# Sparse experts, first and last layer: the second part of tokens takes the places that the first part left free

## The chip, the core and the metric

One core of one Trainium2 chip runs the whole program in one launch. The time is the device time of that core in microseconds, the median of several executions. TensorE is called PE here, its weight loads PEld, VectorE DVE, ScalarE ACT, GpSimd POOL, and SyncE SP.

## The reference, cut to what matters

Four layers follow each other. Each adds an attention block (16 or 8 heads, sequences of 64 tokens) and then a feed-forward block to `x`, which is 64 x 64 tokens of 128 numbers. Two of the feed-forward blocks are the ones that the change touches:

```python
# first layer: two of eight experts per token (silu, 128 -> 512 -> 128)
k_probs, k_idx = jax.lax.top_k(jax.nn.softmax(xf @ router_w.T), 2)
h = jax.nn.silu(jnp.einsum('ech,ehf->ecf', buf, w1))      # buf: rows gathered by expert
out_buf = jnp.einsum('ecf,efh->ech', h, w2)
combined = jnp.sum(pair_out.reshape(N, K, H) * k_probs[..., None], axis=1)

# last layer: the nearest of eight centroids per token (gated, 128 -> 2x256 -> 128)
ids = jnp.argmin(_dist2(xn, centroids), axis=-1)
for e in range(N_EXPERTS):
    a, g = jnp.split(xn @ up_w[e], 2, axis=-1)
    out = jnp.where((ids == e)[..., None], (a * jax.nn.silu(g)) @ down_w[e], out)
return out + skip
```

The third layer has a plain linear block (F2), the second another layer of sparse experts with a fixed capacity (F1). Neither is restructured.

## The kernel before

The 4,096 tokens are 32 tiles of 128 (`NT = 32`), paired into 16 pairs. The stages run in this order: attention A0, experts F0, attention A1, experts F1, attention A2, the linear block F2 (interleaved), attention A3, experts F3. F0 and F3 are the sparse blocks of the change.

**How a sparse block works.** A router gives every row an expert. The rows are sorted by expert into slots: a slot is 128 rows that all go through the weights of one expert. POOL writes the rows of a tile to their places in a buffer in HBM (`F0_xbuf`, `F3_xbuf`) with an indirect DMA (`pool_scatter`, L2738; 128 rows of 512 B in F0, of 1,028 B in F3). SP fetches groups of up to four slots back (L366). PE turns a group (`pe_turn`, L1022), multiplies each slot by its expert's weights up (L640 in F0, L1135 in F3) and down (L649, L1155), with ACT and DVE between. An expert that has 300 rows takes three slots, the last of them partly empty. F0 reads its results back with indirect gathers (L2549) and F3 scatters them straight to the output (L2790).

**Two parts.** The routing of all tokens is known only at the end of the attention stage. So the tokens are split: `PARTS` puts 14 tiles in the first part and 18 in the second for F0 (`HALF`), and `PARTS3` puts 16 and 16 for F3 (`HALF3`). The first part is sorted and scattered while attention still runs (tables `AHEAD0`, `EARLY0`, `EARLY3`: at which step of the attention loop POOL issues which scatters). Its slots are then computed while the second part is scattered. Each part is sorted by itself, so each part needs up to seven slots beyond its number of full ones: `SLOTS` is 2 x 14 + 7 = 35 and 2 x 18 + 7 = 43, together `NS` = 78; `SLOTS3` is 23 and 23, together `NS3` = 46. The loops run over all of these slots, filled or not.

**What orders the work.** Each engine has its own program, written by hand, and runs it in order. `dve_route` and `dve_route3` compute for part `h` the place of each row (`idxS`) and the expert of each slot (`etF[h]`). In F0, `pool_choices` issues the 36 scatters of the second part. Each waits for the slot six before it to be multiplied up (`f_up`), and one or two short memsets follow it (`pool_pause`, L2741). In F3, `pool_nearest` issues 16 scatters, the last ten each followed by a pause. SP's `fetch` waits for the whole part (`scat[h]`) and then for the ring of four groups. `pool_choices` also gathers the results of the first 14 tiles while the last slots are computed, and DVE adds them up (`dve_combine`).

## Time and profile before

| | us |
|---|---|
| median of 3 runs | 1335.94 |
| lowest and highest | 1332.85 and 1340.6 |
| the profiled execution's own time | 1343.11 |
| its span, first to last instruction | 1341.3 |

The profiled execution is 7 us above the median. What lies outside its span is 1.8 us. A line of the profile gives the start in us, the duration, the engine, the source line and the operation; a bracket at the end is the idle time of that engine just before, and what ended it. "remote" and "issue" stand for a wait whose cause the profile doesn't show.

### The profile page before, as it was taken

What the parts mean: (1) busy time and instruction counts of PE and PEld (TensorE: products, weight loads), DVE (VectorE), ACT (ScalarE), POOL (GpSimd) and SP (SyncE); (2) the same over time, 40 slices, a digit from 0 to 9 for tenths busy, and PEclk for the clock granted to TensorE, in tenths of its full rate; (3) what the DMA queues carried; (4) which work ended last, traced back from release to release, by engine and by line L of the source; (5) the groups of instructions that cost most, each with busy time, mean ns of one, the idle gap of its engine ahead of it and who ended that gap; (6) DMA issues with size and microseconds to landing.
All of it is one profiled execution on the core that took longest, in us unless ns stands there. A gap on an engine that the chain in (4) does not pass through costs nothing.

```text
span 1341.3 us, 31777 instructions
## 1 busy us (share of the span) xinstructions
PE 1132.5 (84%) x11911; PEld 901.6 (67%) x11911; DVE 887.1 (66%) x2202; ACT 786.7 (59%) x1651; POOL 788.2 (59%) x864
## 2 busy tenths in 40 slices
PE   5999886899997877775898799887789999988795
PEld 4777665899984555554687577666657778766463
...
DMA packets 94104, 83.55 MB, mean 62 GB/s; under 512 B 12760, under 2 KB 83037, under 8 KB 93825
## 3 DMA queue, kind: packets, MB, share of 16 engines
...
q14 instruction: 54, 0.43, 0.1%
...
## 4 chain that ended last, share of the span: by engine, by line
PE 47%; DVE 22%; issue 10%; ACT 9%; POOL 6%; another core or an unknown queue 5%; DMA 1%; SPq 0%; POOLq 0%; DVEq 0%; ACTq 0%
PE bP L649 5%; PE bS L732 4%; PE bS L640 3%; PE b L758 3%; DVE mx L1914 3%; PE bS L886 2%; PE bP L745 2%; POOL F_xbuf L2738 2%; ACT uni L1237 2%; DVE uni L1910 2%; PE bP L895 2%; PE b L906 2%; PE b L640 2%; PE bS L1135 2%
## 5 line engine op out<-in xcount | busy, mean ns | idle before, releaser
L2599 POOL TENSOR_TENSOR uni<-uni,mx 128x1024 f32<-128x1024 f32 x96 | 182.6, 1902 | 154.0 <-DVE mx L1914 106.6
L2738 POOL DMA_INDIRECT F_xbuf<-rows,idxS x128 | 128.4, 1003 | 60.2 <-issue 21.4
L758 PE MATMUL b<-Vall,uni 128*64 128x18 f32 x3072 | 113.4, 217 | 42.8 <-ACT uni L1280 33.0
L758 PEld LDWEIGHTS b<-Vall,uni 128*64 128x64 f32 x3072 | 108.1, 147 | 55.7 <-issue 32.5
L2549 POOL DMA_INDIRECT gb<-F_ybuf,idxG x104 | 105.5, 1014 | 66.0 <-PE b L640 24.8
L732 PE MATMUL bS<-uni,Qx 64*64 64x256 f32 x1536 | 119.0, 429 | 13.7 <-ACT uni L1237 8.8
L745 PE MATMUL bP<-k_ident,uni 128*128 128x128 f32 x768 | 116.3, 301 | 5.7 <-ACT uni L1274 5.7
L1274 ACT ACTIVATE uni<-uni 128x1024 f32<-128x1024 f32 x96 | 101.5, 1057 | 29.2 <-POOL uni L2599 28.8
L1280 ACT ACTIVATE uni<-bP 128x512 f32<-128x512 f32 x192 | 105.6, 594 | 17.9 <-PE bP L745 11.7
L745 PEld LDWEIGHTS bP<-k_ident,uni 128*128 128x128 f32 x768 | 97.5, 155 | 15.6 <-ACT uni L1274 12.8
L732 PEld LDWEIGHTS bS<-uni,Qx 64*64 64x64 f32 x1536 | 54.1, 145 | 58.7 <-issue 26.8
L1819 DVE COPY uni<-bP 128x512 f32<-128x512 f32 (+1 forms) x20 | 13.6, 678 | 120.8 <-PE bP L649 110.2
L649 PE MATMUL bP<-big,uni 128*128 x624 | 83.6, 276 | 1.1 <-issue 0.9
L1914 DVE TENSOR_REDUCE mx<-uni 128x16 f32<-128x1024 f32 x64 | 78.1, 1220 | 2.2
L649 PEld LDWEIGHTS bP<-big,uni 128*128 128x128 f32 x624 | 76.1, 192 | 2.7 <-issue 2.7
L2790 POOL DMA_INDIRECT out_dram<-uni,idxT x46 | 45.2, 983 | 33.8 <-DVE uni L2502 17.8
L1384 ACT ACTIVATE uni<-Qx,km 128x256 f32<-128x256 f32 x128 | 54.4, 502 | 6.3 <-PE bS L886 3.8
L640 PE MATMUL bS<-uni 128*128 128x128 f32 x416 | 57.2, 281 | 0.5 <-issue 0.3
L1896 DVE SCALAR_TENSOR_TENSOR uni<-uni 128x1024 f32<-128x1024 f32 x32 | 39.7, 1242 | 23.3 <-ACT uni L1255 20.8
L1255 ACT ACTIVATE uni<-bS 128x1024 f32<-128x1024 f32 x32 | 32.5, 1015 | 36.2 <-PE bS L732 36.1
L640 PEld LDWEIGHTS bS<-uni 128*128 128x128 f32 x416 | 52.2, 197 | 0.9 <-issue 0.7
L1352 ACT ACTIVATE uni<-big 128x512 f32 x78 | 49.2, 630 | 4.9 <-issue 2.2
...
## 6 DMA issues: line engine op xcount, KB each, us to landing
...
uni<-F_xbuf SPq DMA_DIRECT2D x18, 256.0 KB
F_ybuf<-uni SPq DMA_DIRECT2D x18, 256.0 KB
uni<-ctx_dram SPq DMA_DIRECT2D x32, 128.0 KB
...
```

Of the source, the lines that this page charges most:

```text
L640: ins = T.matmul(HB3[c % 3][:, 128 * j:128 * j + 128], hT_of(c)[1][:, 128 * j:128 * j + 128], x_, start=True, stop=True)
L649: ins = T.matmul(YB[g % 2][:, 128 * k_:128 * k_ + 128], hT_of(c)[0][:, 128 * j:128 * j + 128], big2[:, bass.ds(expert[c] * 512 + 128 * j, ...
L732: ins = T.matmul(o, pQx[v % 2][e][rows_, 128 * i + 64 * b:128 * i + 64 * b + 64], kx[rows_, :, tk], start=kind != 1, stop=kind != 1 or e == 1)
L745: ins = T.transpose(bP[:, 128 * c:128 * c + 128], pS[t % 3][:, 128 * c:128 * c + 128], ident[:, :])
L758: ins = T.matmul(b7[64 * b:64 * b + 64, 144 * i + 18 * c:144 * i + 18 * c + 18], pPT[t % 2][:, 128 * c + 64 * b:128 * c + 64 * b + 64], pV ...
L1274: S.activation(pS[t % 3], pS[t % 3], ACT.Exp, scale=(1.0, -(8 ** -0.5) / SMALL, 1.0)[kind]).then_inc(*b_ex.up)
L1280: S.activation(pPT[t % 2][:, 512 * h:512 * h + 512], bP[:, 512 * h:512 * h + 512], ACT.Copy).then_inc(*gone.up)
L1384: ins = S.activation(kx[:, n, :], src, ACT.Copy, scale=km4[:, n:n + 1])
L1914: V.tensor_reduce(m_, s3, AX_X, ALU.max).then_inc(*b_mx.up)
L2549: G.indirect_dma_start(gb[n], None, rows_, bass.IndirectOffsetOnAxis(ap=idxG[:, t, c:c + 1], axis=0)).then_inc(*gathered[n].up)
L2599: g.raises(G.tensor_tensor(s3, s3, mx3[t % 3][:, :].unsqueeze(2).to_broadcast([128, 16, 64]), ALU.subtract), b_sb, L, t)
L2738: G.indirect_dma_start(SP[L][0], bass.IndirectOffsetOnAxis(ap=idxS[:, t, c:c + 1], axis=0), rows3[:, t, :] if L == "F3" else XA[:, t, :], ...
```

## The change

The first part now consists of 16 tiles in F0 (32 choices of 128 rows) and of 20 tiles in F3. Of each expert's rows only the full slots come first. The partly filled slot of each expert is laid behind all of them, in the region of the second part, and the second part's rows first fill these open places before they start slots of their own. So the two parts together need only one set of seven extra slots: 64 + 7 = 71 in F0 and 32 + 7 = 39 in F3. The first part alone has 25 slots (2 x 16 - 7) in F0 and 13 (20 - 7) in F3, the second 46 and 26.

For this, DVE gets new steps (`dve_open`, `dve_lanes`, `dve_left`, `dve_experts`). The scatters of the second part lose their pauses and, in F0, their waits on `f_up`. The first group of the second part is no longer turned ahead in F0 but just before its first slot. The early scatters move to later steps of the attention loops. The results of the first 14 tiles (`AGAIN0`) may be gathered only after slot 39 (`DONE0`), where before it was slot 35.

```diff
-HALF = 14
+HALF = 16
-SLOTS = [2 * (b - a) + 7 for a, b in PARTS]
-NS = sum(SLOTS)
+NS = 2 * NT + 7
+SLOTS = [2 * HALF - 7, NS - 2 * HALF + 7]
+DONE0 = 2 * HALF + 7
+AGAIN0 = 14
-HALF3 = 16
+HALF3 = 20
-SLOTS3 = [b - a + 7 for a, b in PARTS3]
-NS3 = sum(SLOTS3)
+NS3 = NT + 7
+SLOTS3 = [HALF3 - 7, NS3 - HALF3 + 7]
...
             for g in range(NGF):
-                if g + 3 < NGF:
+                if g + 3 < NGF and g + 3 != GA:
                     fetch(g + 3)
                 sp_store(q, L, g, *GROUPS[g])
+                if g + 3 == GA:
+                    fetch(GA)
...
-        AHEAD0 = {26: (0, 1), 27: (1, 3)}
-        EARLY0 = {27: (3, 6), 28: (6, 9), 29: (9, 12), 30: (12, 15), 32: (15, 22), 34: (22, 25), 36: (25, 2 * HALF)}
-        EARLY3 = {29: (0, 5), 30: (5, 8), 31: (8, 10), 32: (10, 12), 33: (12, 14), 34: (14, 15), 35: (15, HALF3)}
+        AHEAD0 = {28: (0, 1), 29: (1, 3)}
+        EARLY0 = {29: (3, 6), 30: (6, 9), 31: (9, 12), 32: (12, 22), 34: (22, 27), 36: (27, 2 * HALF)}
+        EARLY3 = {33: (0, 6), 34: (6, 10), 35: (10, 13), 36: (13, 16), 37: (16, 18), 38: (18, HALF3)}
...
-                    if i == GROUPS[g][0] + 1 and g + 1 < NGF:
+                    if i == SLOTS[0]:
+                        turn(GA)
+                    if i == GROUPS[g][0] + 1 and g + 1 < NGF and g + 1 != GA:
                         turn(g + 1)
...
+            else:
+                yield go(V.tensor_tensor, cum[0][:, 8:16], count, opened[:, 0:8], ALU.subtract)
+                yield go(V.tensor_scalar, cum[0][:, 8:16], cum[0][:, 8:16], 1.0 / 128.0, 0.5 - 1.0 / 256.0, ALU.mult, ALU.add)
+                yield go(V.tensor_scalar, cum[1][:, 8:16], cum[0][:, 8:16], MAGIC, MAGIC, ALU.add, ALU.subtract)
+                yield go(V.tensor_scalar, cum[1][:, 8:16], cum[1][:, 8:16], 0.0, None, ALU.max)
+                yield go(V.tensor_tensor_scan, cum[0][:, 8:16], ones[:, 0:8], cum[1][:, 8:16], 0.0, ALU.mult, ALU.add)
+                yield go(V.scalar_tensor_tensor, last, cum[0][:, 7:15], -1.0, sm("revi"), ALU.add, ALU.add)
+                yield go(V.tensor_scalar, last, last, 128.0, None, ALU.mult)
...
+            yield go(V.tensor_tensor, of_lane(over_), along(full), of_lane(ranks), ALU.is_le)
+            yield go(V.tensor_tensor, of_lane(over_), of_lane(over_), along(rts[:, 56:64]), ALU.mult)
+            yield go(V.tensor_tensor, of_lane(to), of_lane(ranks), along(at_), ALU.add)
+            yield go(V.tensor_tensor, to, to, over_, ALU.add)
...
             for t in range(HALF, NT):
                 for c in range(2):
-                    k = 2 * (t - HALF) + c
-                    g.wait_ge(f_up, L, k - 6)
                     pool_scatter(g, L, t, c, 1)
-                    for i in range(2 if k < 8 else 1):
-                        pool_pause(g)
...
-            for t in range(HALF):
-                g.wait_ge(f_up, L, SLOTS[0] + 4 + 2 * t)
+            for t in range(AGAIN0):
+                g.wait_ge(f_up, L, DONE0 + 4 + 2 * t)
                 pool_gather(g, L, "A1", t)
...
             for t in range(HALF3, NT):
                 pool_scatter(g, L, t, 0, 1)
-                if t >= HALF3 + 6:
-                    pool_pause(g)
```

The order of POOL's instructions changes at three places. The first is the end of A0 and the start of F0. `L2599` (now `L2657`) subtracts the row maxima of one attention tile, `L2611` (now `L2669`) is the reciprocal root for one pair of tiles, and the DMAs are scatters. Before:

```order
L2599 TENSOR_TENSOR uni<-uni,mx_0 128x1024
L2738 DMA F_xbuf<-rows,idxS 18176x128 x3
L2599 TENSOR_TENSOR uni<-uni,mx_1 128x1024
L2611 TENSOR_TENSOR fm<-fmq,k_small 128x2
L2738 DMA F_xbuf<-rows,idxS 18176x128 x7
L2611 TENSOR_TENSOR fm<-fmq,k_small 128x2
L2738 DMA F_xbuf<-rows,idxS 18176x128 x3
L2611 TENSOR_TENSOR fm<-fmq,k_small 128x2
L2738 DMA F_xbuf<-rows,idxS 18176x128 x4
L104 MEMSET still 128x256 x2
L2738 DMA F_xbuf<-rows,idxS 18176x128
```

After, on the same engine from the same tile on (the x37 are five early scatters and the 32 of the second part):

```order
L2657 TENSOR_TENSOR uni<-uni,mx_0 128x1024
L2796 DMA F_xbuf<-rows,idxS 17408x128 x3
L2657 TENSOR_TENSOR uni<-uni,mx_1 128x1024
L2796 DMA F_xbuf<-rows,idxS 17408x128 x3
L2669 TENSOR_TENSOR fm<-fmq,k_small 128x2
L2796 DMA F_xbuf<-rows,idxS 17408x128 x10
L2669 TENSOR_TENSOR fm<-fmq,k_small 128x2
L2796 DMA F_xbuf<-rows,idxS 17408x128 x5
L2669 TENSOR_TENSOR fm<-fmq,k_small 128x2
L2796 DMA F_xbuf<-rows,idxS 17408x128 x37
```

Behind the last attention tile there were 13 early scatters and are now 23, and the 36 spaced ones of the second part are 32 in a row.

The second place is POOL at the end of A3. `L2711` (now `L2769`) scales the rows of a pair for F3, `L2705` (now `L2763`) and `L2662` (now `L2720`) are reciprocal roots of two different norms. Before, from the pair with number 12 on:

```order
L2711 TENSOR_TENSOR rows<-rows,R 128x2x128
L2738 DMA F_xbuf<-rows,idxS 5888x257 x2
L2705 TENSOR_TENSOR fm<-fm,k_small 128x4
L2662 TENSOR_TENSOR ln_0<-ln_0,k_small 128x2
L2738 DMA F_xbuf<-rows,idxS 5888x257
L2711 TENSOR_TENSOR rows<-rows,R 128x2x128
L2738 DMA F_xbuf<-rows,idxS 5888x257
L2705 TENSOR_TENSOR fm<-fm,k_small 128x4
L2662 TENSOR_TENSOR ln_1<-ln_1,k_small 128x2
L2711 TENSOR_TENSOR rows<-rows,R 128x2x128
L2705 TENSOR_TENSOR fm<-fm,k_small 128x4
L2711 TENSOR_TENSOR rows<-rows,R 128x2x128
```

After, from the same pair on:

```order
L2769 TENSOR_TENSOR rows<-rows,R 128x2x128
L2796 DMA F_xbuf<-rows,idxS 4992x257 x6
L2763 TENSOR_TENSOR fm<-fm,k_small 128x4
L2720 TENSOR_TENSOR ln_0<-ln_0,k_small 128x2
L2796 DMA F_xbuf<-rows,idxS 4992x257 x4
L2769 TENSOR_TENSOR rows<-rows,R 128x2x128
L2796 DMA F_xbuf<-rows,idxS 4992x257 x3
L2763 TENSOR_TENSOR fm<-fm,k_small 128x4
L2720 TENSOR_TENSOR ln_1<-ln_1,k_small 128x2
L2796 DMA F_xbuf<-rows,idxS 4992x257 x3
L2769 TENSOR_TENSOR rows<-rows,R 128x2x128
L2796 DMA F_xbuf<-rows,idxS 4992x257 x2
```

All 20 early scatters of F3 now stand behind pair 12, where before four of 16 did. Behind the last row shown follow a root, two more scatters, the last pair, and the 12 scatters of the second part in a row.

The third place is PE in F0, where the second part's first slot begins. Turning a group (`L1030`, before `L1022`) now stands directly ahead of the slot that uses it:

```order
L670 TENSOR_LOAD etF1 [waits n_tab]
L670 ISA x2
L1030 MATMUL b0<-k_ident,uni 128x128 [waits fetched3]
L1030 MATMUL b0<-k_ident,uni 128x128 x3
L646 MATMUL bS<-uni 128x128 [waits f_wc,f_ec]
```

`f_ec` is ACT's copy of the turned group. Before, the group was turned two slots ahead, so that this copy was done when PE came to it.

## Rows read from the trace of the kernel before

**Rows 1.** Windows by stage: us, each engine's busy time, PE clock, DMA share.

```profile
core 0: us, PE busy (x) PEld busy (x) DVE busy (x) ACT busy (x) POOL busy (x), PEclk, DMA share, GB/s
232.00:396.00 164.00, 156.36 (x1331) 153.33 (x1332) 38.51 (x102) 109.70 (x181) 77.97 (x111) 0.96 0.32 89
985.00:1224.00 239.00, 224.42 (x2617) 177.31 (x2610) 204.14 (x587) 172.81 (x429) 150.38 (x208) 0.95 0.06 18
1224.00:1322.00 98.00, 82.61 (x399) 53.05 (x399) 39.65 (x109) 32.04 (x85) 54.41 (x63) 0.90 0.28 84
```

**Rows 2.** Timeline, PE in F0: turns of groups, one per four slots.

```profile
250.73 0.60 PE L1022 MATMUL b<-k_ident,uni 128*128 128x128 f32 x4
...
258.31 0.60 PE L1022 MATMUL b<-k_ident,uni 128*128 128x128 f32 x4
...
278.67 0.60 PE L1022 MATMUL b<-k_ident,uni 128*128 128x128 f32 x4
...
286.25 0.60 PE L1022 MATMUL b<-k_ident,uni 128*128 128x128 f32 x4
...
293.83 0.60 PE L1022 MATMUL b<-k_ident,uni 128*128 128x128 f32 x4
```

**Rows 3.** Chain of work that ended last, about where F0's second part begins.

```profile
303.08 2.98 DMA F_xbuf<-rows,idxS
306.06 0.02 issue
306.07 3.11 DMA uni<-F_xbuf
309.18 0.04 issue
309.23 0.66 PE b L1022 x4
```

**Rows 4.** Timeline, POOL at the end of A0 and start of F0; PE's first turn.

```profile
214.10 0.96 POOL L2738 DMA_INDIRECT F_xbuf<-rows,idxS  x1 [0.30 <-issue]
...
215.36 0.96 POOL L2738 DMA_INDIRECT F_xbuf<-rows,idxS  x1 [0.30 <-issue]
...
228.09 0.73 POOL L2611 TENSOR_TENSOR fm<-fmq,k_small 128x2 f32<-128x2 f32 x1
...
231.61 0.95 POOL L2738 DMA_INDIRECT F_xbuf<-rows,idxS  x1 [0.30 <-issue]
...
238.62 1.06 PE L1022 MATMUL b<-k_ident,uni 128*128 128x128 f32 x4
...
243.19 1.02 POOL L2738 DMA_INDIRECT F_xbuf<-rows,idxS  x1 [10.62 <-DVE idxS L1784]
```

**Rows 5.** Windows of F0 by the spacing of the scatters: 1.82, 1.46 and about 1.8 us.

```profile
243.00:258.00 15.00, 15.00 (x124) 15.00 (x123) 2.24 (x7) 11.54 (x19) 13.05 (x25) 0.90 0.24 71
258.00:274.00 16.00, 14.29 (x105) 12.18 (x103) 1.50 (x4) 8.19 (x14) 13.99 (x22) 1.00 0.26 78
```

**Rows 6.** Timeline, POOL near the end of F0: the first root of A1.

```profile
387.43 0.72 POOL L2575 TENSOR_TENSOR lnp<-lnq,k_small 128x2 f32<-128x2 f32 x1 [13.52 <-DVE lnq L1866]
```

**Rows 7.** Timeline, end of A3: POOL, then PE's first turn of F3.

```profile
1180.16 1.12 POOL L2738 DMA_INDIRECT F_xbuf<-rows,idxS  x1 [0.17 <-issue]
...
1205.84 0.74 POOL L2711 TENSOR_TENSOR rows<-rows,R 128x256 f32<-128x256 f32 x1
...
1220.81 1.01 POOL L2705 TENSOR_TENSOR fm<-fm,k_small 128x4 f32<-128x4 f32 x1 [1.43 <-DVE fm L2141]
1223.08 0.64 POOL L2711 TENSOR_TENSOR rows<-rows,R 128x256 f32<-128x256 f32 x1 [1.26 <-ACT rows L1417]
...
1224.26 1.06 PE L1022 MATMUL b<-k_ident,uni 128*128 128x128 f32 x4
```

**Rows 8.** Timeline, start of F3: second part's places, slots 9 and 13, a late ACT.

```profile
1232.72 0.17 DVE L2239 CAST idxS<-rt 128x16 uint32<-128x16 f32 x1
...
1242.91 1.02 PE L1135 MATMUL b<-big,uni 128*128 x2
...
1244.64 0.38 ACT L1560 ACTIVATE uni<-bS 128x256 f32<-128x256 f32 x1 [5.31 <-PE b L1135]
...
1265.47 1.58 PE L1135 MATMUL bS<-big,uni 128*128 x2
```

**Rows 9.** Timeline, steady part and end of F3.

```profile
1306.56 0.60 PE L1022 MATMUL b<-k_ident,uni 128*128 128x128 f32 x4
...
1313.10 0.49 PE L1022 MATMUL b<-k_ident,uni 128*128 128x128 f32 x3
...
1321.06 1.02 PE L1135 MATMUL b<-big,uni 128*128 x2
...
1333.39 0.98 POOL L2790 DMA_INDIRECT out_dram<-uni,idxT  x1 [0.31 <-issue]
```

**Rows 10.** Chain of work that ended last, while the buffers are zeroed.

```profile
68.62 3.02 issue
```

More of the change, by code:

```diff
@@ L265, in build @@
         scat = [sig(f"scat{h}", 16, F0=2 * (b - a), F1=(0, NT)[h], F3=PARTS3[h][1] - PARTS3[h][0]) for h, (a, b) in enumerate(PARTS)]
-        fetched = [sig(f"fetched{i}", 16, F0=NGF // 4, F1=2, F3=NG3 // 4) for i in range(4)]
-        stored = [sig(f"stored{i}", 16, F0=NGF // 2, F1=8) for i in range(2)]
+        fetched = [sig(f"fetched{i}", 16, F0=len(range(i, NGF, 4)), F1=2, F3=len(range(i, NG3, 4))) for i in range(4)]
+        stored = [sig(f"stored{i}", 16, F0=len(range(i, NGF, 2)), F1=8) for i in range(2)]
         gathered = [sig(f"gathered{i}", 16, F0=8, F1=3 + EARLY // 8 + (8 if i % 4 >= 2 else (NT - EARLY) // 4),
@@ L1363, in act_choices @@
                     weights(i + 2)
-                if i == GROUPS[g][0] + 1 and g + 1 < NGF:
+                if i == SLOTS[0]:
+                    turn(GA)
+                if i == GROUPS[g][0] + 1 and g + 1 < NGF and g + 1 != GA:
                     turn(g + 1)
@@ L1730, in dve_route @@
             gap = gaps[:, t0:t1].unsqueeze(2)
-            take(736)
-            ct = take(384)
-            ch = take(48)
             sums = lg2
@@ new lines, in dve_lanes, with of_lane, along @@
+        def dve_lanes(d, h, ranks, to, over_, nt):
+            go = d.step
+            at_, full = (rts[:, 8:16], rts[:, 16:24]) if h == 0 else (opened[:, 8:16], opened[:, 0:8])
+            def of_lane(a):
+                return a.rearrange("p (e t) -> p e t", t=nt)
+            def along(a):
+                return a.unsqueeze(2).to_broadcast([128, 8, nt])
+            yield go(V.tensor_tensor, of_lane(over_), along(full), of_lane(ranks), ALU.is_le)
+            yield go(V.tensor_tensor, of_lane(over_), of_lane(over_), along(rts[:, 56:64]), ALU.mult)
+            yield go(V.tensor_tensor, of_lane(to), of_lane(ranks), along(at_), ALU.add)
+            yield go(V.tensor_tensor, to, to, over_, ALU.add)
@@ new lines, in dve_experts @@
+        def dve_experts(d, h, slots, grid, ch):
+            go = d.step
+            first, n = (0, slots[0]) if h == 0 else (slots[0], slots[1])
+            if h:
+                yield go(V.tensor_scalar, opened[:, 32:40], rts[:, 32:40], opened[:, 31:32], None, ALU.add)
+            at, w = (rts[:, 32:40], 8) if h == 0 else (opened[:, 16:39], 23)
+            ct = grid[:, 0:w * n].rearrange("p (c e) -> p c e", e=w)
+            yield go(V.tensor_tensor, ct, at.unsqueeze(1).to_broadcast([128, n, w]),
+                     K["chunk"][:, first:first + n].unsqueeze(2).to_broadcast([128, n, w]), ALU.is_le)
+            if h:
+                yield go(V.tensor_tensor, ct, ct, K["turns"][:, 0:w].unsqueeze(1).to_broadcast([128, n, w]), ALU.mult)
+            yield go(V.tensor_reduce, ch[:, 0:n].unsqueeze(2), ct, AX_X, ALU.add)
+            if h == 0:
+                yield go(V.tensor_scalar, ch[:, 0:n], ch[:, 0:n], 7.0, None, ALU.min)
+            d.after(d.n)
+            V.tensor_copy(etF[h][:, 0:n], ch[:, 0:n]).then_inc(*n_tab.up)
+            yield False
@@ L1837, in dve_choices @@
                         next(then)
-                v, late = divmod(i - SLOTS[0] - 12, 4)
-                if late == 0 and 0 <= v < HALF // 2:
+                v, late = divmod(i - DONE0 - 10, 4)
+                if late == 0 and 0 <= v < AGAIN0 // 2:
                     dve_combine(d, L, v)
@@ L2036, in dve_pairs @@
                     advance(route, 1 if 18 <= s < 26 else 2 if s < 33 else 3)
-                if s % 2 == 0 and kind == 1 and pair(s // 2 + 3) and not s // 2 + 3 < HALF // 2:
+                if s % 2 == 0 and kind == 1 and pair(s // 2 + 3) and not s // 2 + 3 < AGAIN0 // 2:
                     CB(s // 2 + 3)
@@ L2542, in pool_gather @@
             v, i = t // 2, t % 2
-            rows_ = SP[L][1][0:128 * (SLOTS[0] + 1), :] if L == "F0" and t < HALF else SP[L][1]
+            rows_ = SP[L][1][0:128 * (DONE0 + 2), :] if L == "F0" and t < AGAIN0 else SP[L][1]
             g.wait_ge(b_cb, stage, v - 2)
@@ L2613, in pool_pairs @@
             for s in range(-9, NT + 7):
-                if pending == "F0" and s + 9 == HALF:
+                if pending == "F0" and s + 9 == AGAIN0:
                     for i in range(2):
-                        g.wait_ge(stored[i], pending, NGF // 2 - 1)
-                if kind == 1 and tile(s + 9) and not s + 9 < HALF:
+                        g.wait_ge(stored[i], pending, len(range(i, NGF, 2)) - 1)
+                if kind == 1 and tile(s + 9) and not s + 9 < AGAIN0:
                     pool_gather(g, pending, L, s + 9)
@@ L2873 @@
         "DS": (np.arange(128) // 2 * 128 + np.arange(128) % 2 * 4096)[None, :].repeat(128, 0).astype(f),
-        "chunk": wide(np.arange(48).astype(f), (128, 48)),
+        "chunk": wide(np.arange(72).astype(f), (128, 72)),
+        "turns": wide(np.where(np.arange(24) % 8 == 7, -7, 1).astype(f), (128, 24)),
         "places": wide((8192 + np.arange(PARTN)).astype(f), (128, PARTN)),
```

95 lines of the change are left out of this document (51 added, 44 removed).

## The prediction

> **What bounds the kernel now.** I read the windows by stage first [rows 1]. In the F0 window PE is busy for 156.4 of 164 us, so F0 costs what its slots cost on PE, plus stalls. In F3 PE is busy for 82.6 of 98 us, with a hole near the start. In A3 no engine is full (PE 224 and DVE 204 of 239 us), so a few more POOL instructions there are free until its end. The change works on the number of slots, on the stalls between them, and on the two seams where a part's scatters must land before PE can begin.
>
> The slot pitch of F0 is read from the turns. Undisturbed, four slots take 7.58 us (250.73 to 258.31 and 286.25 to 293.83), 1.895 us each. Between 258.31 and 278.67 two groups take 20.36 instead of 15.16 us, so 5.2 us are lost [rows 2]. That is where scatters stand 1.46 us apart; at 1.82 us nothing is lost, and in the window 243 to 258 PE is full, while in 258 to 274 it isn't [rows 5]. Without pauses a scatter takes 0.96 us and 0.30 us of issue, 1.26 together [rows 4]. From the start of the last scatter of a part to the turned group pass 2.98, 3.11 and the issues, 309.23 - 303.08 = 6.15 us [rows 3].
>
> The slot pitch of F3 is (1313.10 - 1306.56) / 4 = 1.64 us [rows 9]. But slots 9 to 13 take 22.6 us (1242.91 to 1265.47) and not 6.5: 16 us of stall, in which even an ACT that could run does so 5.31 us late [rows 8]. The 16 scatters of the second part (rows of 1,028 B, twice those of F0) run there, 1.0 us of stall for each. The same quotient in F0 is 5.2 / 12 = 0.43 for the dozen scatters of that stretch.
>
> All is summed against the profiled execution, 1343.1 us. The median is 1335.9, 7.2 lower.
>
> **End of A0: +3.8.** Behind the last tile 23 early scatters stand in place of 13, and three fewer inside the loop. The last root of A0 ran at 228.09 and the last early scatter at 231.61, the first turn at 238.62 [rows 4]. The moved groups delay that root by some 2 us, and behind it five scatters and not four are left: 230.1 + 5 x 1.26 puts the last one's start at about 236.1 or a little under, and 6.1 later the turn is at 242.2 to 242.4, against 238.6. Nothing hides this, as PE has no other work. Ends: 0, if the roots come on time; +9, if all 10 more (12.6 us) are late and only the old slack of 3.5 us between root and last scatter takes some off.
>
> **Seven slots fewer in F0: -13.3**, 7 x 1.895 [rows 2]. All engines lose their share, since the loops run over filled and empty slots alike.
>
> **The unprefetched turn at slot 25: +1.2.** PE waits for its own 0.60 us [rows 2] and for ACT's copy, which I take at the same length. It is paid once. Whether the data is there is another matter. The places of the second part were ready 4.6 us after the first turn (243.19 [rows 4]). They come 2 us later by the seam and 1.7 by the added DVE steps (three more small at 0.2, three wider at 0.33, estimated from the 0.17 of the cast in [rows 8]), so at 246.9. The last of 32 starts 31 x 1.26 later, at 286; with 6.1, data at 292. Slot 25 is reached at 242.3 + 25 x 1.895 = 289.7, and later by every stall, of which 2.3 us suffice. So I take no wait for data.
>
> **Unspaced scatters in F0: +8.** 32 scatters stand 1.26 apart instead of 1.46 to 1.82. No row shows this density beside F0's PE work. The nearest is the 1.46 spacing [rows 5], 0.43 each: 32 x 0.43 = 13.8, less the 5.2 lost today, +8.6; I take 8. Low end: the loss does not grow with density and shrinks with the shorter stretch, -5 to 0. High end: F3's 1.0 each [rows 8], 32 - 5.2 = +27. I take the nearer row, since the row size is the same there.
>
> **Start of A1: +1.5.** The first root of A1 on POOL starts at 387.43 after 13.52 us of idling, so POOL has slack [rows 6]. The gathers of the first 14 tiles now end 5 slots later relative to the end (at the up of slot 69 of 71, before 65 of 78), and that root stands behind them. 5 to 7 us of lateness go against a root needed some 6 us ahead of the last slot's end. I take +1.5 of 0 to +3. The SP stores that PE's next stage reads stand in the old order.
>
> **A3 to the end of F3: -11.** The step is long, since two seams meet. All 20 early scatters now stand behind pair 12; before, 12 of 16 ran ahead of it, as at 1180.16. POOL has room there until 1205.84, then root 1220.81, rows 1223.08, turn 1224.26 [rows 7]. With the places ready near 1192.5, POOL needs 20 x 1.27 = 25.4 plus its roots and row scalings, some 6 us, so the last early scatter starts at 1223.8 and the first turn is at 1230: +6 (0, if the roots were early anyway; +12, if the last pair's rows wait too). The second part's places follow the first turn by 8.5 us as now (1232.72 - 1224.26 [rows 7, 8]) and by 1.7 more, so at 1240.3. 12 scatters x 1.27 and 6.1 give data at about 1260.6. PE by its own pace takes 18.65 us from the first turn to slot 9 (1242.91 - 1224.26), four pitches of 1.64, and 12 x 1.0 of stall at the same price as before [rows 8], so it reaches slot 13 at 1267.2. Between the two I put slot 13 at 1265, that is, where it is now (1265.47); 1262 to 1271 are the ends. The seam's +6 is thus made good by four stalls fewer and by an earlier start of data. From there 25 slots follow and not 32: 7 x 1.64 = -11.5 [rows 9]. The tail behind the last up (1321.06, last output scatter 1333.39 [rows 9]) gets +0.6, since the last group has two slots and POOL works off its output scatters at 1.29 each.
>
> **Zero fill: -1.** The buffers shrink by 384 KB and 900 KB of zeros. During the fill all engines stood still for 3.02 us once [rows 10]. 0 to -3.
>
> **Sum:** 3.8 - 13.3 + 1.2 + 8 + 1.5 - 11 - 1 = -10.8. The profiled run becomes 1332.3, the median 1325.
>
> One rule speaks against the +8. All engines stopping at once, as at [rows 8], looks like waits for instructions behind scatter traffic. The Trainium skill, "Runtime: NRT & Kernel Launch", section "Instruction fetch mechanics", has the next block of instructions fetched while the current one runs, its cost "mostly hidden". By that rule the sum would be 1317, the first rival. By the 5.2 us of [rows 2] it isn't hidden.
>
> **The rivals.**
> *The stalls don't grow with density.* The +8 becomes 0: 1325 - 8 = 1317. For it: scatters at 1.26 move no more bytes in all, and 32 are fewer than 36, so the disturbed stretch is shorter. Against it: the loss began just when the spacing fell from 1.82 to 1.46 [rows 2, 5]. Chance 0.20.
> *Dense scatters stop PE at F3's rate.* One mechanism, in F0 between 247 and 292: a scatter costs the engines 1.0 us and not 0.43, PE loses 32 us there, where I take 13.2: 1325 + 19 = 1344. It decides from 0.75 us per scatter on, where 24 us are lost in place of 13.2 and the gain of 10.8 is gone; by 0.5% slower it is from 0.96 on. For it: F3's stretch, unspaced for its first six. Against it: F3's rows have twice the bytes. Chance 0.15.
> *POOL's queue gives it back at the seams.* If the last tiles of A0 and A3 cost their upper ends (+9 and +12 against +3.8 and +6, of which A3's slack takes about one), 10 more: 1335. For it: the early scatters all moved late, and the last root is POOL's [rows 4]. Against it: POOL idles for a third of A3 (150 of 239 us [rows 1]). The change then does not do what it says, as slots fall and the time doesn't. Chance 0.22.
>
> **How the numbers follow.** The forecast itself, 1325, has 0.43. Its own range is 1319 to 1331. Measuring this kernel can tell about 0.5% from no change, 6.7 us: faster is below 1329.3, slower above 1342.6. Faster is the first rival and nearly nine tenths of the forecast's chance: 0.20 + 0.38 = 0.58. Same takes the rest of the forecast and the POOL rival, 0.05 + 0.22 = 0.27. Slower is the second rival, 0.15. The range goes from 1309 (the first rival with the low ends of seams and zero fill, -8) to 1342, which leaves out most of the second rival and little else.
>
> **What would show it.** Right: F0 turns 7.58 us apart outside the scatters, and a loss of 10 to 16 us while POOL scatters 1.26 apart; the first turn of F0 near 242; slot 25 reached at 297 to 305 with its data there; F0's last slot at the time of now, within 3 us; F3's first turn near 1230 less what was gained ahead of it, slot 13 some 35 to 41 us behind it, and 25 slots of 1.64 us behind that. The density step is wrong if the loss in F0 is under 6 us (first rival) or over 25 (second). The seam steps are wrong if the turns come at 246 and 1235. The forecast falls if slot 25 or slot 13 waits for data by more than 3 us, or if new stalls show where no scatter runs.

## The result, and the profile after

| | us |
|---|---|
| before, median of 10 runs | 1340.5 (1332.85 to 1348.8) |
| changed, median of 10 runs | 1365.46 (1356.67 to 1369.15) |
| ratio, with its 95% interval | 1.018 (1.015 to 1.021) |
| span of the profiled execution, before and changed | 1341.3 and 1372.9 |

The changed kernel is 1.8% slower, where 1325 was forecast. It lies outside the range. The forecast stood on the median of three runs, 1335.94; on the 1340.5 of ten, its 10.8 us less would be 1329.7. The profiled execution of the changed kernel took 1374.91 us, 9.5 above the median, as the one before stood above its own.

First, where the 31.6 us between the two profiled executions are. I cut both traces at points that exist in each: the 32nd and last subtraction of row maxima on POOL in A0, the first turn of F0, the first subtraction of A1, the last of A2, the first turn of F3, the last output scatter, and the end.

| stretch | before | changed | difference |
|---|---|---|---|
| start to A0's last row maxima | 208.0 | 208.7 | +0.7 |
| to the first turn of F0 (end of A0) | 30.6 | 39.6 | +9.0 |
| to the first row maxima of A1 (F0) | 165.6 | 183.6 | +18.0 |
| to the last row maxima of A2 | 511.0 | 511.8 | +0.8 |
| to the first turn of F3 (A3) | 309.0 | 321.0 | +12.0 |
| to the last output scatter (F3) | 109.1 | 100.8 | -8.3 |
| to the end | 7.9 | 7.3 | -0.6 |

The end of A0, the answer to [rows 4]. Timeline of the changed kernel, POOL, and PE's first turn:

```profile
217.17 1.11 PE L766 MATMUL b<-Vall,uni 128*64 128x18 f32 x32
...
226.71 0.96 POOL L2796 DMA_INDIRECT F_xbuf<-rows,idxS  x1 [0.30 <-issue]
...
228.27 0.36 DVE L1987 RECIPROCAL rd<-b 128x32 f32<-128x32 f32 x1 [10.44 <-remote]
...
230.13 0.72 POOL L2669 TENSOR_TENSOR fm<-fmq,k_small 128x2 f32<-128x2 f32 x1 [2.46 <-DVE fmq L2039]
...
237.15 0.72 POOL L2669 TENSOR_TENSOR fm<-fmq,k_small 128x2 f32<-128x2 f32 x1
...
243.19 0.96 POOL L2796 DMA_INDIRECT F_xbuf<-rows,idxS  x1 [0.30 <-issue]
...
248.33 1.11 PE L1030 MATMUL b<-k_ident,uni 128*128 128x128 f32 x4 [0.91 <-DMA uni<-F_xbuf]
...
253.18 1.99 POOL L2796 DMA_INDIRECT F_xbuf<-rows,idxS  x1 [9.03 <-DVE idxS L1788]
```

The last root comes at 237.15 and not at 230, because ten more scatters stand ahead of it or behind the last tile, and POOL idles only 2.46 us in all this. The last early scatter starts 34.5 us behind the last row maxima (243.19 - 208.73), before it was 23.6.

The 2.46 us have a cause of their own. DVE's reciprocal at 228.27 needs the matmuls that PE ended at 218.28, as far as the trace shows nothing else, and starts 9.99 us behind them, 0.6 us after the end of a run of ten scatters (215.27 to 227.67). Before, the same step followed PE's end (218.53) by 3.2 us, 1.6 us after a run of seven:

```profile
221.74 0.36 DVE L1920 RECIPROCAL rd<-b 128x32 f32<-128x32 f32 x1 [4.97 <-remote]
```

So a run of scatters seems to hold back DVE here, as it does PE in the next stretch. No run tests this by itself.

F0, the answer to [rows 2]. Timeline of the changed kernel, PE, the turns:

```profile
252.00 1.06 PE L1030 MATMUL b<-k_ident,uni 128*128 128x128 f32 x4
...
259.59 0.60 PE L1030 MATMUL b<-k_ident,uni 128*128 128x128 f32 x4
...
302.80 1.06 PE L1030 MATMUL b<-k_ident,uni 128*128 128x128 f32 x4
...
311.47 0.60 PE L1030 MATMUL b<-k_ident,uni 128*128 128x128 f32 x4
```

From 259.59 to 302.80 PE does four slots in 43.2 us in place of 7.6, and the next four take 8.7. That is a loss of 36.7 us, nearly all of it while the second part's 32 scatters run (253.18 to 293.4), 1.15 for each. The kernel before lost 5.2 here. With the 13.3 that seven slots fewer save, 36.7 - 5.2 - 13.3 = 18.2 is the whole difference of the stretch. The windows of the changed kernel, the answer to [rows 5] (the columns are those of [rows 1]), and behind them what the DMA queues moved in 264 to 296:

```profile
253.00:262.00 9.00, 9.00 (x79) 9.00 (x78) 4.24 (x7) 5.49 (x11) 6.99 (x7) 0.95 0.12 38
262.00:298.00 36.00, 9.16 (x31) 6.62 (x30) 0.00 (x0) 2.33 (x4) 24.70 (x26) 0.58 0.15 49
320.00:396.00 76.00, 75.31 (x675) 75.08 (x675) 13.13 (x27) 53.84 (x91) 13.24 (x14) 1.00 0.30 84
```

```profile
## 3 DMA queue, kind: packets, MB, share of 16 engines
q0 software_dynamic: 800, 1.64, 16.1%
```

For the first 9 us of scatters PE is full. Then it issues 31 matmuls in 36 us, and ACT and DVE, which follow it, stand too. The DMA engines are 84% idle, so it is no lack of bandwidth. The chain of waits of the changed kernel shows how PE works there, and when it comes back:

```profile
275.42 0.37 PE bS L646
275.79 1.02 issue
276.81 0.37 PE bS L646
...
299.21 0.37 PE bP L655
299.58 1.72 PE bS L646 x8
```

These are matmuls of one slot, with nothing between them to wait for. PE takes one, and stands idle for about 1.02 us. I call this **starving**: PE is ready, its operands are there, and yet it gets to its next instruction late. The last scatter ends at 294.3, and PE works without gaps only from 299.4 on, 5 us later.

A3 and F3, the answers to [rows 7, 8, 9]. Timeline of the changed kernel, POOL at the end of A3 and start of F3, with PE's turns:

```profile
1225.01 0.69 POOL L2720 TENSOR_TENSOR ln<-ln,k_small 128x2 f32<-128x2 f32 x1 [5.43 <-DVE ln L2182]
...
1226.73 1.16 POOL L2796 DMA_INDIRECT F_xbuf<-rows,idxS  x1 [0.17 <-issue]
...
1258.06 0.96 POOL L2796 DMA_INDIRECT F_xbuf<-rows,idxS  x1 [0.30 <-issue]
...
1264.78 1.12 PE L1030 MATMUL b<-k_ident,uni 128*128 128x128 f32 x4 [4.34 <-DMA uni<-F_xbuf]
...
1277.13 1.01 POOL L2796 DMA_INDIRECT F_xbuf<-rows,idxS  x1 [17.44 <-DVE idxS L2300]
...
1287.34 1.12 PE L1143 MATMUL bS<-big,uni 128*128 x2 [0.16 <-issue]
...
1291.09 0.96 POOL L2796 DMA_INDIRECT F_xbuf<-rows,idxS  x1 [0.30 <-issue]
...
1299.12 0.66 PE L1154 MATMUL b<-k_ident,uni 128*128 128x128 f32 x2 [10.65 <-DVE uni L2549]
...
1305.81 0.60 PE L1030 MATMUL b<-k_ident,uni 128*128 128x128 f32 x4
```

From the first to the last early scatter pass 31.3 us, nearly all of them POOL's own work (26.2 of 33 us busy from 1226 to 1259, and 0.3 us of issue per scatter). Here POOL is the bound. In F3 the group of slot 13 is turned at 1305.81, 41.0 us behind the first turn. PE does not wait for its data there. It is late because it did nothing from 1288.46 to 1299.12, at the end of the 12 scatters and after it. ACT was late too: it takes up the matmuls that ended at 1288.46 at 1295.04, and the profile shows no cause. Before, slot 13 came 41.2 us behind the first turn as well (1265.47 - 1224.26).

### The profile page after: what moved, and what is told of

It reads as the page before. It is cut to its first block, busy times and chain, and to the rows that moved or that the text cites. A ratio compares the mean times of both kernels' runs of the same rounds, so it can differ in the third digit from the quotient of the medians.

```text
span 1372.9 us, 31187 instructions
## 1 busy us (share of the span) xinstructions
PE 1110.4 (81%) x11729; PEld 884.2 (64%) x11729; DVE 888.9 (65%) x2227; ACT 771.8 (56%) x1624; POOL 765.1 (56%) x803
## 4 chain that ended last, share of the span: by engine, by line
PE 41%; DVE 23%; POOL 15%; issue 11%; another core or an unknown queue 4%; ACT 3%; DMA 2%; POOLq 0%; SPq 0%; DVEq 0%; ACTq 0%
PE bP L655 5%; POOL uni L2657 4%; POOL F_xbuf L2796 4%; POOL gb L2607 4%; PE bS L646 3%; DVE mx L1981 3%; PE bS L740 2%; PE bS L894 2%; PE b L766 2%; DVE uni L1971 2%; DVE uni L1977 2%; PE bP L1087 2%; PE bP L903 2%; PE b L646 2%
## 5 line engine op out<-in xcount | busy, mean ns | idle before, releaser
L2657 POOL TENSOR_TENSOR uni<-uni,mx 128x1024 f32<-128x1024 f32 x96 | 182.6, 1902 | 153.7 <-DVE mx L1981 113.0
L2607 POOL DMA_INDIRECT gb<-F_ybuf,idxG x104 | 108.6, 1044 | 124.9 <-DMA F_ybuf<-uni 86.3
L766 PE MATMUL b<-Vall,uni 128*64 128x18 f32 x3072 | 112.2, 216 | 39.8 <-ACT uni L1288 31.9
L1282 ACT ACTIVATE uni<-uni 128x1024 f32<-128x1024 f32 x96 | 101.4, 1056 | 25.8 <-POOL uni L2657 25.0
L1288 ACT ACTIVATE uni<-bP 128x512 f32<-128x512 f32 x192 | 104.9, 594 | 16.7 <-PE bP L753 12.1
L753 PEld LDWEIGHTS bP<-k_ident,uni 128*128 128x128 f32 x768 | 95.5, 153 | 14.9 <-ACT uni L1282 11.7
L1886 DVE COPY uni<-bP 128x512 f32<-128x512 f32 (+2 forms) x19 | 12.4, 656 | 135.2 <-PE bP L655 94.1
L655 PE MATMUL bP<-big,uni 128*128 x568 | 78.6, 279 | 20.1 <-issue 20.1
L655 PEld LDWEIGHTS bP<-big,uni 128*128 128x128 f32 x568 | 71.7, 196 | 20.1 <-issue 20.1
L646 PE MATMUL bS<-uni 128*128 128x128 f32 x376 | 53.1, 283 | 7.3 <-issue 6.6
L2843 POOL DMA_INDIRECT out_dram<-uni,idxT x39 | 38.3, 983 | 36.2 <-DVE uni L2560 26.3
L646 PEld LDWEIGHTS bS<-uni 128*128 128x128 f32 x376 | 48.4, 199 | 9.6 <-issue 8.7
L1263 ACT ACTIVATE uni<-bS 128x1024 f32<-128x1024 f32 x32 | 32.5, 1016 | 34.2 <-PE bS L740 34.2
L1977 DVE SCALAR_TENSOR_TENSOR uni<-bS,lnp,big 128x1024 f32<-128x1024 f32 x32 | 40.9, 1278 | 15.7 <-PE bS L740 11.8
L791 PE MATMUL b<-k_ident,rows 128*128 128x128 f32 x64 | 23.8, 372 | 32.3 <-issue 11.5
```

Source lines behind the costliest of these rows:

```text
L646: ins = T.matmul(HB3[c % 3][:, 128 * j:128 * j + 128], hT_of(c)[1][:, 128 * j:128 * j + 128], x_, start=True, stop=True)
L655: ins = T.matmul(YB[g % 2][:, 128 * k_:128 * k_ + 128], hT_of(c)[0][:, 128 * j:128 * j + 128], big2[:, bass.ds(expert[c] * 512 + 128 * j, ...
L753: ins = T.transpose(bP[:, 128 * c:128 * c + 128], pS[t % 3][:, 128 * c:128 * c + 128], ident[:, :])
L766: ins = T.matmul(b7[64 * b:64 * b + 64, 144 * i + 18 * c:144 * i + 18 * c + 18], pPT[t % 2][:, 128 * c + 64 * b:128 * c + 64 * b + 64], pV ...
L1282: S.activation(pS[t % 3], pS[t % 3], ACT.Exp, scale=(1.0, -(8 ** -0.5) / SMALL, 1.0)[kind]).then_inc(*b_ex.up)
L1288: S.activation(pPT[t % 2][:, 512 * h:512 * h + 512], bP[:, 512 * h:512 * h + 512], ACT.Copy).then_inc(*gone.up)
```

## The experiments

All times are medians, of 7 to 12 runs; x4, z3 and z2 have 4, 4 and 2. Each ratio is against runs of the kernel before on the same chip. "F0 stretch" is the third line of the table above (165.6 before, 183.6 changed), read in each run's own single profile.

| run | us | ratio (95%) | end of A0 | F0 stretch | A3 | F3 |
|---|---|---|---|---|---|---|
| x1_both | 1348.0 | 1.004 (1.001 to 1.008) | 38.9 | 165.3 | 320.9 | 95.5 |
| x2_pauses | 1348.0 | 1.005 (1.001 to 1.008) | 40.9 | 164.5 | 321.2 | 96.6 |
| x3_waits | 1347.9 | 1.005 (1.002 to 1.008) | 39.0 | 165.3 | 321.0 | 99.7 |
| x4_bare_before | 1376.6 | 1.025 (1.020 to 1.030) | 30.1 | 202.3 | 310.0 | 111.5 |
| y1_half16 | 1335.3 | 0.999 (0.997 to 1.001) | 37.5 | 165.4 | 309.2 | 101.4 |
| y2_f3pauses | 1341.3 | 1.002 (1.000 to 1.005) | 37.3 | 163.9 | 321.5 | 96.0 |
| y3_f3only16 | 1334.5 | 0.997 (0.995 to 1.000) | 30.0 | 164.8 | 307.4 | 103.3 |
| y4_f3only20 | 1340.0 | 1.001 (0.998 to 1.003) | 29.9 | 164.6 | 321.1 | 97.2 |
| z1_half18 | 1347.2 | 1.002 (0.999 to 1.004) | 51.6 | 164.9 | 310.8 | 103.3 |
| z2_half_rows | 1378.8 | 1.027 (1.022 to 1.032) | 30.8 | 202.2 | 309.6 | 108.5 |
| z3_bursts | 1357.1 | 1.012 (1.008 to 1.016) | 30.1 | 178.2 | 309.0 | 109.1 |
| w1_paced | 1329.4 | 0.992 (0.989 to 0.995) | 38.3 | 159.1 | 309.3 | 103.5 |

**Is it the missing spacing, and which of the two guards counts?** Four runs on one chip. The first three are the changed kernel with the guards of before put back in F0, both or one (the wait with a lead of eight slots, where before it was six):

```diff
                 for c in range(2):
+                    k = 2 * (t - HALF) + c
+                    g.wait_ge(f_up, L, k - 8)          # x1, x3
                     pool_scatter(g, L, t, c, 1)
+                    for i in range(2 if k < 8 else 1): # x1, x2
+                        pool_pause(g)
```

> The changed kernel, with the pauses of before and a wait on f_up (slot k - 8) put back on the 32 scatters of F0's second part. Theory (PE starves while scatters follow each other at 1.26 us, and nothing breaks the run): the loss of about 35 us in F0 shrinks to some 5, the data for slot 25 come some 8 us after PE is there, first to last up about 144 us instead of 170: 1340. Rival (the loss is the wait for the second part's data at slot 25): spacing makes the data later, 1370 or more.

> The changed kernel with the pauses alone put back in F0 (two after each of the first eight scatters, one after each of the rest), no wait on f_up. If the spacing of 1.46 to 1.8 us is what protects PE: as with both, 1340. If it is the wait, by which POOL stands still while PE is behind: PE still starves in the stretch at 1.46 us, a loss of 15 to 25 us, 1350 to 1360.

> The changed kernel with the wait on f_up alone (slot k - 8), no pauses. POOL runs eight scatters ahead and then goes at PE's pace, one per 1.9 us. If the wait is what protects: a loss of about 5 us, plus some 5 us at slot 25, as the last scatter can start only when slot 23 is up: 1340. If spacing is what protects, the first run of scatters at 1.26 us (12 or so) costs 5 to 10 us more: 1348.

All three give 1348, and take 18 to 19 us out of the F0 stretch. So the bare run of scatters is the cause of F0's loss, and the rival, the wait for data, falls. Neither guard is better than the other, against what I expected of the pauses alone. Each came out some 8 us above the 1340 that I expected (1348 was the other branch for the wait alone, and its burst is indeed there). For F0's part the windows of the run with the wait alone show:

```profile
247.00:256.00 9.00, 9.00 (x77) 9.00 (x76) 4.53 (x8) 5.57 (x11) 6.84 (x6) 0.94 0.12 38
256.00:268.00 12.00, 5.85 (x26) 4.30 (x25) 0.69 (x1) 2.35 (x5) 7.51 (x8) 0.74 0.14 44
268.00:300.00 32.00, 32.00 (x271) 32.00 (x271) 8.21 (x15) 24.96 (x42) 16.65 (x18) 0.94 0.32 94
```

and the turns in its timeline, PE:

```profile
295.55 0.27 PE L1030 MATMUL b<-k_ident,uni 128*128 128x128 f32 x1
...
307.71 1.12 PE L1030 MATMUL b<-k_ident,uni 128*128 128x128 f32 x4 [4.74 <-DMA uni<-F_xbuf]
```

POOL may run eight slots ahead, and does so at once: a burst of 13 bare scatters. Again PE is full for 9 us and then starves, at a cost of 11.3 us (18.9 from 253.9 to 272.8 for four slots). As soon as the wait holds POOL to PE's pace, PE is full. At the turn of the second part PE stands 4.74 us for its data.

With the pauses alone (x2) PE never waits for data, and loses as much in another place. Windows of this run, at 1.82 and at 1.46 us between scatters, and PE's turns:

```profile
252.00:267.00 15.00, 15.00 (x125) 15.00 (x124) 4.93 (x8) 11.65 (x19) 13.28 (x23) 0.91 0.24 67
267.00:292.00 25.00, 19.28 (x130) 17.53 (x128) 4.48 (x9) 10.32 (x18) 22.13 (x35) 0.87 0.27 80
```

```profile
274.60 0.89 PE L1030 MATMUL b<-k_ident,uni 128*128 128x128 f32 x4
...
294.36 1.01 PE L1030 MATMUL b<-k_ident,uni 128*128 128x128 f32 x4
...
306.49 0.27 PE L1030 MATMUL b<-k_ident,uni 128*128 128x128 f32 x1
```

Eight slots take 31.9 us in place of 15.2. The 16.7 us are lost beside 24 scatters 1.46 us apart, 0.70 for each, where the kernel before lost 0.43 with a wait on `f_up` behind the pauses. At 1.82 us nothing is lost, wait or no wait.

> The kernel before, with pauses and the wait on f_up taken from the 36 scatters of F0's second part, nothing else. Theory (an unbroken run of scatters starves PE): the 5 us lost now become 35 to 45, 1370 to 1380. Rival (the loss belongs to the new placement: its wider DVE steps, the turn just before slot 25, or the smaller lead): 1336 to 1345, as before.

```diff
                     k = 2 * (t - HALF) + c
-                    g.wait_ge(f_up, L, k - 6)
                     pool_scatter(g, L, t, c, 1)
-                    for i in range(2 if k < 8 else 1):
-                        pool_pause(g)
```

The kernel before, bare: 1376.6, and the F0 stretch grows by 36.6 us. The placement of the rows has no part in it. With the 5.2 us lost already [rows 2] that is 41.8 / 36 = 1.16 us for each scatter.

**Is it A3's early scatters, and does F3 gain?** Four runs on one chip.

> The changed kernel with the wait on f_up in F0 (as in the run before with the wait alone, 1347.9), and F3's first part of 16 tiles in place of 20, with the early scatters at the steps of before: 9 and 30 slots, 39 as in the change. Theory (the end of A3 is bound by POOL, which has 20 early scatters behind places that are known late): the 12 us lost there go, while slot 9 waits for data until some 37 us after the first turn and 30 slots follow, 86 us in all against 85 to 88: 1336. Rival (A3 became longer by its added DVE steps, not by the scatters): 1348, as without.

```diff
-HALF3 = 20
+HALF3 = 16
-EARLY3 = {33: (0, 6), 34: (6, 10), 35: (10, 13), 36: (13, 16), 37: (16, 18), 38: (18, HALF3)}
+EARLY3 = {29: (0, 5), 30: (5, 8), 31: (8, 10), 32: (10, 12), 33: (12, 14), 34: (14, 15), 35: (15, HALF3)}
```

Held: 1335.3, A3 is back at 309.2. PE comes to slot 9 long before the data do. In the timeline of this run, PE:

```profile
1223.41 1.06 PE L1030 MATMUL b<-k_ident,uni 128*128 128x128 f32 x4
...
1259.22 1.12 PE L1030 MATMUL b<-k_ident,uni 128*128 128x128 f32 x4 [16.71 <-DMA uni<-F_xbuf]
```

Even with a 16.71 us wait, F3 is 7.8 us shorter than before, since 39 slots are worked off and not 46. The rival, the added DVE steps, falls: they are in this run too.

> The changed kernel with the wait on f_up in F0 (1347.9 without more), and one pause after each of F3's 12 scatters of the second part. If PE starves there as in F0 because the scatters are 1.26 us apart: slots 4 to 12 go through sooner and slot 13 is reached 4 to 6 us earlier, 1343. If F3 is bound by the arrival of the second part's data: the last scatter comes 2.4 us later and so does slot 13, 1350.

One `pool_pause` behind each of F3's 12 scatters: F3 96.0 against 99.7 without, 1341.3 in all (on another chip than the 1347.9, so the difference of the medians is only a hint). F3 as a whole gave 95.5 and 96.6 in two runs without such pauses, so its length doesn't settle it. The timelines do. First x3, without the pauses, then this run, PE:

```profile
1272.30 0.66 PE L1154 MATMUL b<-k_ident,uni 128*128 128x128 f32 x2 [9.98 <-issue]
```

```profile
1271.03 1.11 PE L1030 MATMUL b<-k_ident,uni 128*128 128x128 f32 x4 [7.62 <-DMA uni<-F_xbuf]
```

Without pauses PE has a hole of 9.98 us for which the profile shows no wait. With them the hole is gone, PE comes to slot 13 early and waits 7.62 us for its data. The slot's turn comes 34.7 us behind the first turn and not 38.9. So dense scatters starve PE in F3 as well, and without the starving the data are the bound there.

> F0 as in the kernel before (two sets of slots, 14 tiles, pauses and waits), F3 with the shared slots but 16 tiles in its first part and the early scatters and pauses of before: 9 and 30 slots. A0, F0 and A3 should then be those of before. In F3 slot 9 waits for its data until 37 us after the first turn, then 30 slots of 1.64 us, 86 us to the last up against 97: 1332. Rival (slots are no bound in F3, what is saved comes back as waiting for data): 1342, as before.

F0 as before, F3 of 16 tiles with shared slots: 1334.5, just faster. F3 saved 5.8, and A3 kept its 307.4.

> F0 as in the kernel before, F3 as in the change (20 tiles first, 13 and 26 slots, no pauses): one half of the change alone. Theory: +12 at the end of A3, -9 in F3, 1345. Rival (my sum before the run): -11 for both together, 1331.

F3's half of the change alone: A3 +12.1 and F3 -11.9, 1340.0 and no difference. My sum's -11 for the two together falls.

**Why is F0 no shorter with seven slots fewer?** With either guard back the stretch is as long as it was with 78 slots. Three runs on one chip. The first starts from y1_half16, the other two from the kernel before.

> The run with F3's first part of 16 tiles (1335.3), and F0's first part of 18 tiles in place of 16: 29 and 42 slots, 36 early scatters, 28 in the second part, each waiting for the slot six before it; the gathers for the next stage start four slots earlier, so that they fit. Theory (in F0 the first part's slots must cover the second part's scatters at a spacing that PE bears: 25 slots of 1.9 us are 47 us for 32 scatters, 29 slots are 55 us for 28): the stall and the wait for data, some 20 us, mostly go, and from the first turn to the last up pass 140 to 145 us instead of 153.7; the early scatters end later, 46 us behind the last tile's row maxima instead of 38: together -3, 1332. Rival (PE's loss in F0 has nothing to do with that balance): F0 stays at 153, 1343.

```diff
-HALF = 16
+HALF = 18
-AHEAD0 = {28: (0, 1), 29: (1, 3)}
-EARLY0 = {29: (3, 6), 30: (6, 9), 31: (9, 12), 32: (12, 22), 34: (22, 27), 36: (27, 2 * HALF)}
+AHEAD0 = {30: (0, 1), 31: (1, 3)}
+EARLY0 = {31: (3, 6), 32: (6, 20), 34: (20, 28), 36: (28, 2 * HALF)}
...
-                    g.wait_ge(f_up, L, k - 8)
+                    g.wait_ge(f_up, L, k - 6)
...
-                g.wait_ge(f_up, L, DONE0 + 4 + 2 * t)
+                g.wait_ge(f_up, L, DONE0 + 2 * t)
```

Missed: the end of A0 took 51.6 and not 46, and the F0 stretch stayed at 164.9. But its parts are told apart by the trace. The wait for data is gone: in the timeline of this run the second part's first turn has no idle time ahead of it:

```profile
318.52 0.60 PE L1030 MATMUL b<-k_ident,uni 128*128 128x128 f32 x4
```

The burst at the start, 11 scatters, cost 8.4 us. And a new loss came from my own edit: the gathers, moved forward, now ran bare. Timeline of this run, POOL, and its windows:

```profile
360.01 0.99 POOL L2607 DMA_INDIRECT gb<-F_ybuf,idxG  x1 [53.60 <-DMA F_ybuf<-uni]
...
371.32 0.95 POOL L2607 DMA_INDIRECT gb<-F_ybuf,idxG  x1 [0.30 <-issue]
```

```profile
360.00:366.00 6.00, 6.00 (x56) 6.00 (x55) 1.00 (x3) 3.24 (x6) 4.77 (x5) 1.00 0.17 44
366.00:378.00 12.00, 6.37 (x30) 5.35 (x29) 2.18 (x6) 3.45 (x7) 6.63 (x8) 0.75 0.33 88
```

Ten gathers 1.25 us apart, and PE starves from the sixth on. So it isn't the writing that does it: reads by POOL's indirect DMAs do it too.

> The kernel before with F0's 36 scatters of the second part bare, as in the run that took 1376.6, but each writes only the first 64 of its 128 rows (the other rows of the second part stay zero, so that part of the experts' input is left out). If PE starves by the number of rows written in a time: F0 from first turn to last up falls from 190 to 155 to 165 us, 1345. If it starves by the number of scatters, however large: it stays near 190, 1375.

The edit passes 64 of 128 partitions to `pool_scatter`. Half the rows, and the same loss: F0 stretch 202.2 against 202.3. A scatter still took 0.90 us and 0.30 of issue. The windows of this run:

```profile
239.00:245.00 6.00, 6.00 (x54) 6.00 (x53) 1.44 (x6) 3.51 (x7) 4.55 (x5) 0.97 0.10 22
245.00:284.00 39.00, 7.00 (x23) 5.41 (x23) 0.00 (x0) 1.23 (x2) 27.77 (x31) 0.56 0.12 27
```

So it is the number of DMAs that POOL issues in a row, and not the bytes or rows in them. One thing stays the same beside it: a scatter makes 32 packets in the queue list of both runs (800 for 25 in the changed kernel; here 640 from 250 to 274, in which POOL issues 20).

> The kernel before without pauses, and with the wait on f_up ahead of every sixth scatter of F0's second part only: bursts of six at 1.26 us, 7.6 us long, then a stop until PE has come up. In the bare runs PE went on at full speed for some 9 us of unbroken scatters before it slowed down. If it is the length of a run that counts: bursts of six cost nothing or little, 1340. If every scatter at 1.26 us costs PE its share: 36 x 1.0 in place of 5 us, 1370.

```diff
                     k = 2 * (t - HALF) + c
-                    g.wait_ge(f_up, L, k - 6)
+                    if k % 6 == 0:
+                        g.wait_ge(f_up, L, k - 6)
                     pool_scatter(g, L, t, c, 1)
-                    for i in range(2 if k < 8 else 1):
-                        pool_pause(g)
```

Between the two theories: 1357.1, stretch +12.6 us. The first wait that binds is ahead of scatter 12, so the first burst was one of 12, and it cost 10.7 us by the turns; each later burst of six cost up to 2.4. Windows of this run, a burst and the stop behind it, twice:

```profile
263.00:272.00 9.00, 8.29 (x63) 7.86 (x61) 0.00 (x0) 5.50 (x8) 5.74 (x6) 0.88 0.35 101
272.00:276.00 4.00, 3.93 (x32) 3.73 (x33) 1.32 (x4) 3.58 (x7) 0.00 (x0) 1.00 0.45 117
277.00:287.00 10.00, 8.33 (x71) 7.93 (x70) 3.09 (x5) 4.09 (x8) 5.74 (x6) 1.00 0.31 89
287.00:291.00 4.00, 4.00 (x37) 3.93 (x37) 0.76 (x2) 3.76 (x8) 0.00 (x0) 1.00 0.06 16
```

PE is back at full within 1 to 2 us of the end of such a burst of six; behind the 32 scatters of the changed kernel it took 5 us. Put beside each other, the runs cost 2 us for 6 in a row, 11 for 12 or 13, 36.7 for 32 and about 42 for 36. So whatever the length of a run (1.26 us for each), PE gets work of only 3.4 to 5.6 us done beside it, and all the rest is lost.

**A version that beats both.** No burst ahead of PE, and as fast as PE allows.

> The changed kernel with F3's first part of 16 tiles (1335.3 with a wait on slot k - 8 in F0), and in F0 another wait: scatter k of the second part waits for the up of slot 3k/4 - 2, so that POOL never runs ahead in a burst and issues one scatter per 1.42 us from the start, at PE's pace. If the burst of 12 at the start is what costs 11 us in F0: it goes, a few us of loss at 1.42 us remain, the data are there some 2 us after PE reaches slot 25, and from first turn to last up pass 143 us in place of 153.7: 1325 to 1328. If what is lost is only shifted into the wait for the second part's data: 153 as now, 1335.

```diff
-                    g.wait_ge(f_up, L, k - 8)
+                    g.wait_ge(f_up, L, 3 * k // 4 - 2)
```

1329.4 us, 0.992 of before (0.989 to 0.995). The F0 stretch is 159.1, 6.3 less than with the other wait, where I expected 10.7, and the interval is clear of y1's 0.999 (0.997 to 1.001). The burst is shorter, not gone: the wait asks too little. The tenth scatter starts at 260.60 and needs only slot 4, which PE had multiplied up at 252.93. So ten scatters pass the wait at once, and four slots take 15.4 us (253.66 to 269.02). In the timeline, the turns of this run:

```profile
253.66 0.60 PE L1030 MATMUL b<-k_ident,uni 128*128 128x128 f32 x4
...
269.02 0.60 PE L1030 MATMUL b<-k_ident,uni 128*128 128x128 f32 x4
...
301.60 0.66 PE L1030 MATMUL b<-k_ident,uni 128*128 128x128 f32 x4 [2.14 <-DMA uni<-F_xbuf]
```

## Why the prediction was wrong, step by step

- **End of A0, +3.8: measured +9.0.** The mechanism was right and the size off. I let 10 more scatters be half hidden. POOL was idle for 2.46 us in all, so they were paid at nearly 1.26 us each. The upper end that I gave, +9, was the value. That the run of ten scatters itself held DVE back, and so the root by those 2.46 us, was in no term of mine.
- **Seven slots fewer in F0, -13.3: right in itself.** Undisturbed slots of the changed kernel run at the same pitch: 311.47 to 319.05 is 7.58 us for four. The run x3 shows what eats it: 11 us for the burst, and 5 for the data.
- **Unspaced scatters in F0, +8: this is the step that failed.** Measured were 36.7 us lost, 31.5 more than before. I took 0.43 us per scatter from a stretch where they stood 1.46 us apart and a wait on `f_up` held POOL back whenever PE was late. That price holds for the guarded stretch alone. Bare, a scatter costs 0.9 us in a run of 13 and 1.15 in one of 32, and even 1.46 us apart it costs 0.70 without the wait (x2). The row that had the right price was the one I put at the upper end, F3's 1.0 [rows 8]. I had kept it away for its rows of twice the bytes. The half rows show that bytes play no part.
- **Turn ahead of slot 25, +1.2, and no wait for data.** The turn costs 1.29 us (333.89 to 335.18), as forecast. In the changed kernel the starving covers any wait. With the wait on `f_up` back PE stands 4.7 us for the data (x3), and with a first part of 18 tiles not at all. By my sum 2.3 us of stalls were enough to cover the wait, but that counted on scatters 1.26 us apart. Those that keep PE's pace end later.
- **Start of A1, +1.5: no loss found.** From F0's last ups to A1's row maxima the two kernels run alike, and the middle stretch is +0.8.
- **A3 and F3, -11: measured +12.0 - 8.3 = +3.7.** For the run of early scatters, with the roots between them, I had 31.3 us, and from the first to the last it was 31.3. But the first one started at 1226.7, 34.2 us after the 1192.5 that I took, for which I had no row. Of these, 28.5 are what the end of A2 lay later. Of the other 5.7, 2.9 are the places themselves, ready at 1223.9, and 2.8 the root and the row scaling that stood between them and the scatter. The root had waited 5.43 us for DVE, where the routing steps now stand in one piece before the pair's moments. In F3 slot 13 came 41.0 us behind the first turn and not 35: the second part's places took 11.9 us (to 1276.68) instead of 10.2, and PE starved again (no up is recorded between 1287.34 and 1300.42).
- **Tail, +0.6, and zero fill, -1: small as they were.** From the last up to the last output scatter pass 13.4 us and not 12.3. The start of A0 has +0.7, less than run to run (201 to 209 us in fourteen profiles).

Between the 1332.3 that I summed for the profiled run and its 1374.9 lie 42.6 us. F0's scatters are 23.5 of them, A3 with F3 14.7, the end of A0 5.2; the rest cancels.

Of the rivals, two came true at the same time. The second (F3's rate in F0, +19) and the third (both seams at their upper ends, +10) together give 1325 + 29 = 1354 on the median that I used. I treated them as excluding each other, and gave both together no chance. The first, that the stalls don't grow with density, is refuted by x4.

The rule that I weighed, of "Runtime: NRT & Kernel Launch", section "Instruction fetch mechanics" of the Trainium skill, has the next instructions fetched beforehand, at a cost "mostly hidden". In 262 to 298 PE was late for single matmuls for 36 us, and no instruction packet stands in the queue list of 264 to 296. That alone proves little, as 31 matmuls need few instructions. Either the supply of instructions is late there, against the rule, or something else holds PE's sequencer back: the runs don't tell these apart, and this stays open. The page "SBUF — State Buffer" of the Trainium skill, section "Who interferes with whom", says that DMA never contends with a compute engine. For the data that agrees with this trace: at a DMA share of 0.45 (z3, 272 to 276) PE was busy for 3.93 of 4 us, and at 0.15 it starved. For the issuing of DMAs by POOL it does not.

Shown are: bare runs of POOL's DMAs are what starves PE (x1 to x4, z1, z3), whatever their bytes (z2), in F3 as in F0 (y2); the 12 us at the end of A3 come with the first part of 20 tiles (y1, y4). Not told apart is how much of these is the four more scatters, and how much that the places of 20 tiles are known later: the first early scatter starts 283.0 us behind A2's last row maxima, before 264.9. Argued only, from positions in the trace: that A0's end is bound by POOL in the same way. I made no run that undoes it alone, though the end of A0 follows the number of early scatters in all profiles, 30 to 31 us for 28, 37 to 41 for 32, 52 for 36.
